# Moving a lookup table's construction and the zeroing of a sum from one edge pass to the next, and starting the dense pass between the last scatters

### What does this kernel compute?

```python
edge_index = jnp.stack([src, dst])
h = relu(layernorm(x)); x = x + L0(h)   # scores of q[src].k[dst] + edge_weight + dmean@Wd, softmax over ALL edges, v[dst]*attn summed at src, @Wo
h = relu(layernorm(x)); x = x + L1(h)   # MLP of [h[src], h[dst]] summed at dst, then a node MLP
# L2: m = segment_max(edge_weight, dst); ew = exp(edge_weight - m[dst])
#     agg = segment_sum(ew * h[src], dst) / segment_sum(ew, dst); agg / (norm(agg) + 1e-9); MLP; layernorm
h = relu(layernorm(x)); x = x + L2(h)
h = relu(layernorm(x)); x = x + L3(h)   # mean of h[src] at dst; [h, mean] @ W_out.T + b_out
```

### Which lines change?

The construction of the weight table goes from the slots of `p0` to those of `l0`, two slots behind the group that the slot begins. To that end the weights' maxima (`ml`) and the first-of-its-key marks (`new_row`) are kept for all groups. The split of the finished table into three bf16 parts goes behind `l0`. The work of ScalarE and TensorE in `l0` becomes a slot pipeline. The 18 fills of `sum_edge_mlp`, seven of which were in the last slots of `p0` and eleven in every second slot of `l0`, are all in `l0`, one a slot. GpSimd issues the first four slots of the dense pass between the last five scatters of `l3`. One scratch tile moves from the table's memory to `wB`.

```diff
-        ml = sb("ml", [P, 2, U])
+        ml = sb("ml", [P, CH])
+        new_row = sb("new_row", [P, CH])
...
 @block.sync
-                if g < FILLS:
-                    fill(0, g)
-                else:
-                    fill(1, g - FILLS)
+                if g < FILLS:
+                    fill(0, g)
             hold(*p0.due("kfree", G))
             for g in range(G):
                 if g >= 2:
                     hold(*l0.due("kfree", g - 1))
                 spread(l0, g, R_SRC, KD[:, g % 2, :])
-                if g % 2 == 0 and early + g // 2 < FILLS:
-                    fill(1, early + g // 2)
+                if g < FILLS:
+                    fill(1, g)
...
 @block.gpsimd
             hold(*l0.due("scat", 64 * G))
+            hold(l0["tabled"], 1)
...
                         scatter(ph, g, target, sums, width)
+                        if ph is l3 and g >= G - LATE and g < G - 1:
+                            pool_slot_of(begun)
+                            begun += 1
...
-                hold(*ph.due("scat", 64 * G))
+                if ph is not l3:
+                    hold(*ph.due("scat", 64 * G))
+            for k in range(begun, pool_slots):
+                pool_slot_of(k)
...
 @block.scalar  (out of act_p0: scaled, oh16)
+            def act_l0(at):
+                a, b, t = at(0), at(1), at(TLAG)     # TLAG = 2
+                if (d := at(2)) is not None:
+                    put_y(l0, d, RV, 1)
+                scaled(0)
+                scaled(1)
+                if t is not None:
+                    act.wait_ge(l0["oh"], t + 1)
+                    act.activation(oh16, oh, ACT.Copy, scale=ABSENT).then_inc(l0["oh16s"], 1)
+                if b is not None:
+                    act.wait_ge(*l0.due("mT", b + 1))
+                    cp(hTA[:, :, :], bank(0)).then_inc(l0["mTs"], 1)
+                scaled(2)
+                scaled(3)
...
 @block.tensor  (out of pe_p0: tab)
+            def pe_l0(at):
+                a, b, t = at(0), at(1), at(TLAG)
+                if t is not None:
+                    for u in range(U):
...
+                        o = pb[:, 6 + u % 2, 0:TF]
+                        pe.matmul(o, ones16[0:1, :], far_row, start=True, stop=False)
+                        pe.matmul(o, oh16[:, u, :], f1[:, u % 2, :], start=False, stop=False)
+                        pe.matmul(o, oh[:, u, :], ohv[:, u % 2, :], start=False, stop=True).then_inc(l0["tab"], 1)
+                if b is not None:
...
+                    per_tile(1, hTA, wo[:, :]).then_inc(l0["y"], 1)
+                if a is not None:
...
+                    over_group(0, rows_at(RV, a)).then_inc(l0["mT"], 1)
...
 @block.vector  (out of dve_p0: one_hot, oh, table_max)
+            def dve_l0(at):
+                a, t = at(0), at(TLAG)
+                one_hot(0)
+                one_hot(1)
+                if t is not None:
+                    for u in range(U):
+                        ins = ts(oh[:, u, :], iota_f[:, 0:P], col_of(keyp, t, u), col_of(new_row, t, u),
+                                 ALU.is_equal, ALU.mult)
+                    ins.then_inc(l0["oh"], 1)
+                if a is not None:
...
+                        .then_inc(l0["msgs"], 1)
+                    v.wait_ge(*keys_due(l0, a, 1))
+                    rows_out(c, l0, a, keyS, offS, junk)
+                table_max(0)
+                one_hot(2)
+                table_max(1)
+                one_hot(3)
+                table_max(2)
+                if a is not None:
+                    if a > 0:
+                        v.wait_ge(*l0.due("mT", a))
+                    select(l0, a, keyS)
+                table_max(3)
+            in_slots(dve_l0, 2)
+            v.wait_ge(l0["tabmax"], U * G)
+            for k in range(3):
+                c(v.tensor_copy(tparts[:, k, :], table))
+                if k < 2:
+                    c(tt(table, table, tparts[:, k, :], ALU.subtract))
+            v.sem_inc(l0["tabled"], 1)
```

More of the change, by code:

```diff
@@ L190, in build_gnn @@
         flat = lambda t: t[:, :, :].rearrange("p u c -> p (u c)")
-        junk = [flat(wA)[:, 0:P // 2].bitcast(bf16), cut(ar_tab, 2 * P, dt=bf16),
+        junk = [flat(wA)[:, 0:P // 2].bitcast(bf16), flat(wB)[:, 0:P].bitcast(bf16),
                 flat(wA)[:, P // 2:2 * P].bitcast(bf16), flat(wA)[:, 2 * P:4 * P].bitcast(bf16)]
@@ L260, in phase_sems @@
             return p
-        p0 = phase_sems("p0", "rs kvq copied prod scored oh oh16s f1 ohvs tab tabmax", "kfree var sd xn xT hT", 2, "gs gd")
-        sm = phase_sems("sm", "hmax allmax shifted exp hsum allsum tabled")
-        l0 = phase_sems("l0", "", "kfree oidx msgs sel mT mTs y ysb scat", 1)
+        p0 = phase_sems("p0", "rs kvq copied prod scored", "kfree var sd xn xT hT", 2, "gs gd")
+        sm = phase_sems("sm", "hmax allmax shifted exp hsum allsum")
+        l0 = phase_sems("l0", "oh oh16s f1 ohvs tab tabmax tabled", "kfree oidx msgs sel mT mTs y ysb scat", 1)
         wx = phase_sems("wx", "shifted exp")
@@ L398, in in_slots @@
                 slot(lambda lag: s - lag if 0 <= s - lag < G else None)
+        TLAG = 2
         block = ctx.enter_context(nc.Block())
@@ L432, in fill @@
                              first_row.unsqueeze(1).broadcast_to([P, ZR, w])).then_inc(s_zero[k], 16)
-            early = G - FILLS
             for g in range(G):
@@ L626, in _, with pool_slot_of @@
             PO = LF + 2
-            slots(pool_slot, NG - 1 + PO)
+            pool_slots = NG + PO
+            begun = 0
+            def pool_slot_of(k):
+                pool_slot(lambda lag: Group(k - lag, (k - lag) % R, (k - lag) // 4, (k - lag) // R) if 0 <= k - lag < NG else None,
+                          None)
+            for ph, zero, one_in, per, target, sums, width, first, gaps in (
+                    (l1, s_zero[1], gather1, 2 * U, S1, RD, C, 4, 21), (l2, s_zero[2], gather2, U, S2, RV, AW, 9, 19),
+                    (l3, s_zero[3], gather3, U, S3, RD, C, 10, 18)):
+                done = 0
+                for g in range(-1, G):
+                    if g >= 0:
+                        if ph is l1:
+                            hold(*l1.due("oidx", g + 1))
+                        scatter(ph, g, target, sums, width)
+                        if ph is l3 and g >= G - LATE and g < G - 1:
+                            pool_slot_of(begun)
+                            begun += 1
+                    goal = min(per * G, per * first + per * (G - first) * (g + 1) // gaps)
+                    for k in range(done, goal):
+                        one_in(k)
+                    done = goal
+                    if g < 0:
+                        hold(zero, 16 * FILLS)
+                assert done == per * G
+                if ph is not l3:
+                    hold(*ph.due("scat", 64 * G))
+            for k in range(begun, pool_slots):
+                pool_slot_of(k)
         @block.scalar
@@ L650, in act_p0 @@
                 a, b, d = at(0), at(1), at(2)
[L652 to L655, removed]
                 def copies(u):
@@ L664, in copies @@
                     cp(qs[:, u, :], pb[:, 2 + u, KV:KV + QW]).then_inc(p0["copied"], 1)
-                if b is not None:
-                    act.wait_ge(*p0.due("oh", b + 1))
-                    act.activation(oh16, oh, ACT.Copy, scale=ABSENT).then_inc(p0["oh16s"], 1)
                 copies(0)
-                scaled(b, 1)
                 copies(1)
@@ L674, in act_p0 @@
                     root(sd[:, :], mv[:, 1, :]).then_inc(p0["sd"], 1)
-                scaled(b, 2)
                 if a is not None:
@@ L681, in act_p0 @@
                 copies(2)
-                scaled(b, 3)
                 copies(3)
@@ L689, in act_p0 @@
                     norm_relu(wB, rows_at(RD, a), mv, U).then_inc(p0["xn"], 1)
-                scaled(a, 0)
             in_slots(act_p0, 2)
@@ L699, in put_y, with scaled @@
                 cp(rows_at(sums, g), bank(b)).then_inc(ph["ysb"], 1)
[L701 to L704, removed]
+            def act_l0(at):
+                a, b, t = at(0), at(1), at(TLAG)
+                def scaled(u):
+                    if t is not None:
+                        act.wait_ge(l0["f1"], U * t + u + 1)
+                        act.activation(ohv[:, u % 2, :], f1[:, u % 2, :], ACT.Copy, scale=col_of(ml, t, u))\
+                            .then_inc(l0["ohvs"], 1)
+                if (d := at(2)) is not None:
[10 more added lines that the diff above has]
+                scaled(3)
+            in_slots(act_l0, 2)
             def act_l1(at):
@@ L885, in kvq @@
                               skip_group_check=True).then_inc(p0["kvq"], 1)
[L887 to L899, removed]
                 kvq(0)
@@ L906, in pe_p0 @@
                     transposes(1, wB, p0["xT"])
-                tab(0)
                 kvq(2)
-                tab(1)
                 kvq(3)
-                tab(2)
-                tab(3)
             in_slots(pe_p0, 2)
[L916 to L925, removed]
```

(52 more changed lines are left out.)

### What does the profiler show before the change?

The page is one execution under the profiler, slowest core; times in us unless marked ns, Lnnn a source line. Parts: engine busy times, 40 slices in busy tenths (PEclk is TensorE's granted clock), DMA queues, the critical chain, the costliest instruction groups (busy, mean ns, idle before and its releaser), DMA issues.

```text
span 2792.6 us, 37682 instructions
## 1 busy us (share of the span) xinstructions
PE 2109.6 (76%) x9950; PEld 1350.5 (48%) x9950; DVE 1974.8 (71%) x8053; ACT 1547.1 (55%) x4384; POOL 1498.4 (54%) x1307
## 2 busy tenths in 40 slices
PE   4888868303777876565526878389999999999997
PEld 2444434102444443564523444156666666666664
DVE  7999978203665664553425777279999999999996
ACT  3766612001443443232213455189999999999995
POOL 6775035567787776777867887522222222223221
PEclk9999989656998988787767999699999999999997
DMA  6676447634998734686332333479999999999993
GB/s 191 189 208 185 120 115 167 76 27 80 146 144 131 115 59 84 163 192 131 51 37 55 53 53 52 88 187 220 227 216 222 222 222 220 220 220 223 219 217 69
DMA packets 424751, 406.05 MB, mean 145 GB/s; under 512 B 36198, under 2 KB 311385, under 8 KB 424537
## 3 DMA queue, kind: packets, MB, share of 16 engines
q0 software_dynamic: 119136, 142.89, 34.2%
q1 hardware_dynamic: 305401, 260.74, 32.9%
HBM read 195.77 MB, written 182.04 MB: 135 GB/s over the span
## 4 chain that ended last, share of the span: by engine, by line
PE 40%; POOL 28%; issue 15%; DMA 10%; DVE 6%; ACT 2%; POOLq 0%; DVEq 0%; ACTq 0%
PE pb L999 8%; PE pb L851 5%; PE pb L1032 5%; POOL sum_weighted L561 4%; POOL sum_mean L561 4%; POOL rows_val L573 4%; POOL sum_edge_mlp L561 4%; PE pb L1048 4%; PE pb L858 3%; PE pb L840 3%; PE pb L1073 3%; PE pb L1075 3%; POOL area L573 3%; PE pb L995 2%; POOL sum_attention L561 2%
## 5 line engine op out<-in xcount | busy, mean ns | idle before, releaser
L793 ACT ACTIVATE rows_dst<-rows_src,rows_val 128x128 f32<-128x128 f32 x1176 | 472.6, 488 | 1.6 <-DVE rows_val L1500 1.6
L615 POOL DMA_DIRECT2D rows_src<-sum_attention x98 | 86.8, 896 | 583.1 <-DMA rows_src<-in_x 521.0
L638 ACT ACTIVATE sd<-mv,eps 128x4 f32<-128x4 f32 (+1 forms) x125 | 37.1, 297 | 452.4 <-DVE mv L1096 452.4
L1429 DVE BATCH_NORM_STATS2 rows_val<-rows_src 128x6 f32<-128x128 f32 x1176 | 236.4, 277 | 45.4 <-DMA rows_src<-sum_attention 45.2
L835 PE MATMUL pb<-ident,wA 128*128 128x128 f32 x400 | 72.8, 312 | 234.0 <-DVE wA L1363 103.5
L561 POOL DMA_INDIRECT sum_attention<-rows_val,idxO x100 | 159.8, 1598 | 124.5 <-DMA sum_attention<-rows_val,idxO 82.3
L1032 PE MATMUL pb<-ident,rows_dst 128*128 128x128 f32 x1176 | 178.9, 275 | 47.2 <-ACT rows_dst L793 43.4
L635 ACT ACTIVATE rows_dst<-pb 128x512 f32<-128x512 f32 x271 | 158.8, 586 | 99.2 <-PE pb L851 97.0
L939 PE MATMUL pb<-area 128*128 128x396 bf16 x300 | 64.9, 340 | 181.7 <-DVE pb L1320 173.6
L561 POOL DMA_INDIRECT sum_edge_mlp<-rows_dst,idxO x100 | 162.3, 1623 | 45.0 <-issue 29.2
L561 POOL DMA_INDIRECT sum_weighted<-rows_val,idxO x100 | 159.6, 1596 | 49.8 <-issue 26.8
(11 more groups left out here) (239 smaller groups left out, 6471.1 us busy)
## 6 DMA issues: line engine op xcount, KB each, us to landing
sum_weighted<-zeros SPq DMA_DIRECT2D x18, 1430.0 KB
rows_src<-sum_weighted SPq DMA_DIRECT2D x98, 260.0 KB, 5.9
sum_attention<-bo_b SPq DMA_DIRECT2D x18, 1408.0 KB
sum_edge_mlp<-zeros SPq DMA_DIRECT2D x18, 1408.0 KB, 7.5
sum_mean<-zeros SPq DMA_DIRECT2D x18, 1408.0 KB
rows_src<-in_x SPq DMA_DIRECT2D x98, 256.0 KB, 5.9
rows_val<-sum_edge_mlp SPq DMA_DIRECT2D x98, 256.0 KB, 6.0
rows_src<-sum_attention POOLq DMA_DIRECT2D x98, 256.0 KB, 4.2
```

Of the source, the lines that this page charges most:

```text
L793: ins = act.activation(o[:, u, :], i[:, u, :], func, scale=m[:, 2, t:t + 1], bias=m[:, 3, t:t + 1])
L1429: ins = v.bn_stats(st16[g][:, tile0 + u, :], tiles[:, u, 0:C])
```

### How long did it take before?

| | |
|---|---|
| time, median of 3 runs | 2797.86 us (2797.2 to 2797.99) |
| profiled execution: time, span | 2794.31 us, 2792.6 us |
| busy share PE / DVE / ACT / POOL | 76% / 71% / 55% / 54% |
| chain that ended last, by engine | PE 40%, POOL 28%, issue 15%, DMA 10%, DVE 6% |
| DMA over the span | 406.05 MB, mean 145 GB/s |

### Faster or slower?

Run time went down by 2.9%.

The changed kernel takes 2718.36 us (median of 4 runs, 2713.98 to 2720.89) against 2797.93 us for the kernel before in the same comparison: a ratio of 0.971, 95% interval 0.9691 to 0.9728. The profiled execution spans 2715.0 us, 77.6 us less than before.

A forecast was written before the change was run, and what follows sets the result against it. VectorE was taken to bound the first pass, GpSimd the scatter pass. From 2797.9 us, -67 (first pass), +8 (scatter pass) and -15 (last pass) gave 2724 us, range 2698 to 2752.

The forecast's parts named there:

- 4.3 us of VectorE's work would leave each turn: First pass: four maxima, four one-hots and four key compares leave each VectorE turn, 4.3 us of 12.25, leaving 7.95 us.
- GpSimd's gathers would set the first pass's step next: First pass: eight gathers take 10.0 us a group, over VectorE's remaining 7.95 us, so GpSimd sets the step.
- The first pass's -67 us: First pass: with gathers setting the step, the scatter pass begins at about 297 instead of 364 us.
- about 19 us: End of first pass: three shortened turns behind the last gather, about 19 us, before an 11 us softmax.
- The scatter pass's +8 us: Scatter pass: some 17 groups at 12 us beside fills, eight at 9.7, first scatter 12 us in; 294 us in all.
- still under the scatters: Scatter pass: the table brings VectorE and TensorE from 5.6 to about 10.5 us a group, below the scatters' time.
- first scatter 12 us in: Start of scatter pass: the first scatter comes 12 us in, a term of the 294 us forecast.
- The dense pass's -15 us: Last pass: starting four dense turns between scatters that wait 2.5 us for landing saves 15 us.
- The first turns took 23 us: Start of dense pass in the kernel before: turns after 1805.6 us took 23 us, the basis of the -15 us.
- 8 us for delayed scatters: Last scatters beside the early dense turns: an allowance of 8 us for their delay, within the -15 us.
- Zeroing: Rival: taking seven fills out of the first pass shortened it; with them back, 2750 us or more; no chance given.
- The way to the other side: Scatter pass: table chain at 2.4 us a tile doesn't overlap, turn 15.3 us, pass +97 us, time 2813 us; slower 0.03.

### Why the forecast of faster was right, and where steps of it missed

**The main cause: the first pass had VectorE as its limit, and the scatter pass had VectorE idle.** The first pass gathers x at both ends of the edges and computes the attention scores; the scatter pass adds the weighted rows to the attention table. Before, VectorE was busy for 67.7 of 70 us at 140 to 210 us and for 3.2 of 130 us at 510 to 640 us, while the scatters went on alone. Windows of the kernel before (busy us of TensorE, its weight loads, VectorE, ScalarE, GpSimd; granted clock; DMA share; GB/s), then the first pass of the changed one:

```profile
140.00:210.00 70.00, 59.37 (x246) 31.99 (x244) 67.73 (x253) 47.55 (x134) 53.05 (x56) 1.00 0.72 208
...
510.00:640.00 130.00, 5.97 (x27) 2.63 (x26) 3.19 (x10) 2.48 (x3) 75.83 (x49) 0.53 0.45 49
```

```profile
140.00:210.00 70.00, 53.00 (x203) 36.56 (x201) 52.44 (x219) 42.43 (x135) 53.30 (x55) 0.77 0.72 214
```

Moving the construction of the weight table alone, with zeroing and dense turns as before, took the kernel from 2795.8 to 2727.87 us, 68 of the 80 us. The forecast that 4.3 us of VectorE's work would leave each turn held: sixteen turns of the changed kernel take 10.1 us each (statistics at 107.09 to 269.07 us), and VectorE's busy time per turn fell from 11.9 to 7.6 us. The Trainium skill's page "Perfetto Trace Analysis", section "Optimization Strategy", says that where the most-contended engine differs between regimes, interleaving them may help. Here that engine changes from VectorE, 97% busy in the first stretch and 2% in the second, to GpSimd, and setting the table's work between the scatters gave the 68 us, so the run agrees.

**That GpSimd's gathers would set the first pass's step next** was right. A redundant ninth gather per group of edges, beside the eight that the kernel needs, made the first pass of the changed kernel 32.0 us longer (300.7 to 332.7) and that of the kernel before 3.2 us, whose time stayed at 1.0007 (0.9997 to 1.0017). GpSimd shows no more than 53.3 of 70 us busy while it sets the pace: between two gathers of 0.94 us lies 0.30 us that is not counted as busy, and of 47.2 us that GpSimd was idle before gathers at 70 to 268 us, 43.6 were such steps and only 3.6 a wait for a landing.

**The first pass's -67 us** came to -63.6. The step that failed is the tail behind the last gather, put at "about 19 us" for three shortened turns: from the last statistics to the greatest score it took 24.2 us (269.07 to 293.31), hardly less than the 26.8 us before (328.25 to 355.00). Two other terms were off too: the last gather landed at 269.0 instead of 267 us, and the softmax, put at 11 us, took 7.4 us from the greatest score on, which hid part of the miss. Behind the last gather the turns aren't VectorE's any more; each product waits for a matmul and a copy. In the changed kernel TensorE had been idle for 4.16 us ahead of 275.7 us, and then a pair of matmuls took 1.27 instead of 0.73 us, the chip's lower clock level (1.2 GHz) against the higher (2.4 GHz). The Trainium skill's page "TensorE: Matmul & The Clock Gate", section "Part 1: The HAM clock gate", says that recent activity of the array decides between these two clocks; the trace of the changed kernel agrees. The gap just ahead doesn't settle it alone: behind one of 1.53 us the pair took 0.73 us in the changed kernel (285.90 us) and 1.27 us with the table moved alone (287.84 us). In that run TensorE's clock averaged 0.61 from 270 to 300 us and the tail took 29.8 us.

**The scatter pass's +8 us** came to -1.4, and two steps failed. The forecast had scatters at 12 us a group beside zeroing and 9.7 us without, from the 11.5 us measured before; in the changed kernel the step is 10.56 us in both. And it had the table's work bring VectorE and TensorE to 10.5 us a turn, "still under the scatters": the turn was sized well, but it sets the step now. (The forecast's "first scatter 12 us in" was 14.9 us in both traces.) What GpSimd waited for in the scatter pass, in us, times and longest, first before, then after:

```profile
POOL sum_attention L561 <- DMA sum_attention<-rows_val,idxO: 82.3, 23, 11.0
...
POOL sum_attention L561 <- ACT rows_val L635: 0.6, 2, 0.3
```

```profile
POOL sum_attention L560 <- ACT rows_val L648: 59.7, 18, 3.4
...
POOL sum_attention L560 <- DMA sum_attention<-rows_val,idxO: 21.3, 5, 11.0
```

Before, 23 starts waited for the scatter ahead to land; after, 18 wait for the group's sums, which leave a slot that TensorE and VectorE fill (236 and 220 of 265 us busy at 310 to 575 us). The chain of waits crosses one such step (354.91 to 365.48 us) with 8.2 us of VectorE, 1.3 of TensorE and 0.6 of ScalarE. So the table went in without making the pass longer, but the pass is no longer at the scatters' own 9.6 us a group. Each kernel has one wait of 11.0 us for a landing; its cause stays open.

**The dense pass's -15 us**, for starting its first four turns between the last scatters, came out about right by luck, with both terms mis-sized. "The first turns took 23 us" was the gain assumed, and the dense pass got 16.7 us shorter; "8 us for delayed scatters" was the cost, and the last five groups' scatters kept their pace: from the fifth-last group's start to the last group's it took 42.1 us with dense turns between, 41.6 in the kernel before (1692.98 to 1735.12, 1754.51 to 1796.06), and 42.2 in the changed kernel with the turns put back (1690.23 to 1732.43). Putting the four turns back behind the last scatter made the dense pass 992.0 instead of 974.3 us and the time 2729.64 instead of 2718.36 us. The +4.1 us of the three edge passes between are no price of these turns: without the turns they take 1154.3 us, with them 1155.7 and, with the ninth gather, 1151.5.

**Zeroing**, as the reason for a shorter first pass, was rightly given no gain: with the table moved, the time is 2727.87 us with seven fills in the first pass and 2729.64 us with all in the scatter pass.

**The way to the other side**, a table chain that doesn't overlap at 15.3 us a turn, didn't happen: the turn is 10.56 us. Its price of 2.4 us a tile was read at 340.4 to 345.2 us of the kernel before, where TensorE ran score products between those of the table. The sum of -74 against -77.6 in the traces is close by luck: the scatter pass came out 9.4 us better than forecast, the first pass 3.4 us worse, the three edge passes, put at nothing, 4.1 us worse, and the dense pass 1.7 us better.

### What carries over to other kernels?

Look for two neighbouring stretches in which one engine is full and then idle, and move work that only the later one's reader needs; then work out the step of the next engine in line, here 10.0 us of gathers under 12.25 us, because no turn gets shorter than that, and work out the tail behind the last turn by its own chain. Size the pass that takes the work by its own chain in one slot, and expect the releaser to change even where the length doesn't. A redundant unit of the suspected limit, put into both kernels, shows in one run each whether it sets the pace.

### What did the runs show of the hardware?

Zeroing DMAs of 1.4 MB, one per scatter step, did not lengthen the step of the changed kernel (10.56 us beside them and without), but there each group's sums set the step, not the landing of the scatter ahead. In the three steps beside them that ended with the landing of the scatter ahead (315.60 to 345.85 us) it was 9.97 to 10.25 us. In the kernel before the step beside them was 11.35 us (392.19 to 494.33 us, nine steps) and 9.6 us later. Fills and scatters start together in both (416.38 and 416.32 us before, 397.44 and 398.35 us after), and SyncE's loads of the edge keys come twice as often per scatter before; what makes the difference wasn't tried.

The first pass ran at a granted clock of 0.77 to 0.82 from 70 to 270 us in the changed kernel, where it had been 1.00. Its chain of waits lies on the gathers up to the last one, so this cost nothing there. In the tail, where matmuls are on the chain, the last product group took 8.6 us at the lower clock, with the table moved alone, and 4.8 us at the higher, in the changed kernel: 3.8 of the 5.8 us by which the first pass differs between the two. What led to the lower clock there wasn't tried; a gather that landed late beside the fills stands ahead of it.
